# One-hot matrices built chunk by chunk, and weight transposes moved into layer 1 of a graph network

## The edit

The build of the one-hots for layers 0, 1 and the rounds is four instructions, each comparing a row of lane numbers with one number per partition, instead of one comparison of two broadcast operands. The layer 3 keeps its own build. The loads of the four weight matrices and two biases, and the transposes, stand at the beginning of layer 1, before its loop; the blocks go up to four to a PSUM bank, 13 copies instead of 32. `w_ih` is loaded into the place that `w_comb` has later, the others into buffers of their own instead of the ring. The biases' additions stand behind VectorE's loop. The phase `gated_weights` is gone.

```diff
 def build_onehots(dve, K, S, q, cols):
-    dve.tensor_tensor(K["onehot"][:, q], K["iota_row"][:, None, 0:LANES].to_broadcast([128, HALF, LANES]),
-                      K["rec"][:, cols, 1:2].to_broadcast([128, HALF, LANES]), ALU.is_equal).then_inc(S.onehot, 1)
+    lanes = K["rec"][:, cols, 1]
+    for k in range(HALF):
+        last = dve.tensor_scalar(K["onehot"][:, q, k, :], K["iota_row"][:, 0:LANES], lanes[:, k:k + 1], None,
+                                 ALU.is_equal)
+    last.then_inc(S.onehot, 1)
...
+class GatedWeights:
+
+
+    def __init__(self, sb, sem, bank, K, w_ih, w_hh, b_ih, b_hh, l0_w, l1_w):
+        self.K, self.biases = K, (b_ih, b_hh)
+        self.plan = (("w_ih", w_ih, K["w_ih_t"]), ("w_hh", w_hh, K["w_hh_t"]), ("l0_w", l0_w, K["l0_t"]),
+                     ("l1_w", l1_w, K["l1_t"]))
+        self.raw, self.jobs = [], []
+        for name, w, t in self.plan:
+            rows, cols = w.shape[0] // 128, w.shape[1] // 128
+            if name == "w_ih":
+
+                raw = K["w_comb"][:].rearrange("p s g -> p (s g)").rearrange("p (q k) -> p q k", k=w.shape[1])
+            else:
+                raw = sb(name, [128, rows, w.shape[1]])[:]
+            self.raw.append(raw)
+
+            for k in range(cols):
+                for q in range(0, rows, 4):
+                    n = min(4, rows - q)
+                    self.jobs.append(([raw[:, q + j, k * 128:(k + 1) * 128] for j in range(n)],
+                                      t[:, k, q * 128:(q + n) * 128]))
+        self.b_raw = [sb("b_ih", [128, 6]), sb("b_hh", [128, 6])]
+        self.tr = [bank("tr0"), bank("tr1")]
+        self.loaded, self.tr_ok, self.tr_used = sem("w_loaded"), sem("w_tr_ok"), sem("w_tr_used")
+
+    def load(self, nc, sp):
+        for (name, w, t), r in zip(self.plan, self.raw):
+            sp.dma_start(r, w.rearrange("(q p) k -> p q k", p=128)).then_inc(self.loaded, 16)
+        with nc.allow_non_contiguous_dma(reason="a few biases by partition"):
+            for b, r in zip(self.biases, self.b_raw):
+                sp.dma_start(r[:], b.rearrange("(q p) -> p q", p=128)).then_inc(self.loaded, 16)
+
+    def transpose(self, pe):
+        pe.wait_ge(self.loaded, 16 * 6)
+        for n, (blocks, _) in enumerate(self.jobs):
+            if n >= 2:
+                pe.wait_ge(self.tr_used, n - 1)
+            for j, block in enumerate(blocks):
+                last = pe.transpose(self.tr[n % 2][:, j * 128:(j + 1) * 128], block, self.K["ident"][:])
+            last.then_inc(self.tr_ok, 1)
+
+    def keep(self, act):
+        for n, (blocks, dst) in enumerate(self.jobs):
+            act.wait_ge(self.tr_ok, n + 1)
+            act.copy(dst, self.tr[n % 2][:, 0:len(blocks) * 128]).then_inc(self.tr_used, 1)
+
+    def add_biases(self, dve):
+        dve.wait_ge(self.loaded, 16 * 6)
+        dve.tensor_tensor(self.K["b_rz"][:], self.b_raw[0][:, 0:4], self.b_raw[1][:, 0:4], ALU.add)
+        dve.tensor_copy(self.K["b_n"][:, 0, :], self.b_raw[0][:, 4:6])
+        dve.tensor_copy(self.K["b_n"][:, 1, :], self.b_raw[1][:, 4:6])
+
+
+def layer1(nc, K, T, late, bias, w_ih, w_hh, b_ih, b_hh, l0_w, l1_w):
...
             x2_rows = T["x2"].rearrange("(p t) f -> p t f", p=LANES)
+            gated.load(nc, sp)
             late.load(sp, LATE_LAYER)
...
                             sum_half(pe, K, S, prod, turn, 4 * b + n, D, True, scaled=scaled)
+            gated.transpose(pe)
             turns(pe, 0, body)
...
             stage_first(act, K, S, 2, 0)
+            gated.keep(act)
             turns(act, 0, body)
...
-
-
-def gated_weights(nc, K, w_ih, w_hh, b_ih, b_hh, l0_w, l1_w):
-
-    c, sb, sem, bank = phase(nc, "gw")
-    with c:
-        jobs = []
-        plan = (("w_ih", w_ih, K["w_ih_t"]), ("w_hh", w_hh, K["w_hh_t"]), ("l0_w", l0_w, K["l0_t"]),
-                ("l1_w", l1_w, K["l1_t"]))
-
-        raw, at = [], 0
-        ring = K["rows"][:].rearrange("p r w -> p (r w)")
-        for name, w, t in plan:
-            wide = w.shape[0] // 128 * w.shape[1]
-            raw.append(ring[:, at:at + wide].rearrange("p (q k) -> p q k", k=w.shape[1]))
-            at += wide
-            for q in range(w.shape[0] // 128):
-                for k in range(w.shape[1] // 128):
-                    jobs.append((raw[-1][:, q, k * 128:(k + 1) * 128], t[:, k, q * 128:(q + 1) * 128]))
-        b_raw = [sb("b_ih", [128, 6]), sb("b_hh", [128, 6])]
-        tr = [bank("tr0"), bank("tr1")]
-        loaded, tr_ok, tr_used = sem("loaded"), sem("tr_ok"), sem("tr_used")
-        block = c.enter_context(nc.Block())
-
-        @block.sync
-        def _(sp):
-            for (name, w, t), r in zip(plan, raw):
-                sp.dma_start(r, w.rearrange("(q p) k -> p q k", p=128)).then_inc(loaded, 16)
-            with nc.allow_non_contiguous_dma(reason="a few biases by partition"):
-                for b, r in zip((b_ih, b_hh), b_raw):
-                    sp.dma_start(r[:], b.rearrange("(q p) -> p q", p=128)).then_inc(loaded, 16)
-
-        @block.tensor
-        def _(pe):
-            pe.wait_ge(loaded, 16 * 6)
-            for n, (src, _) in enumerate(jobs):
-                if n >= 2:
-                    pe.wait_ge(tr_used, n - 1)
-                pe.transpose(tr[n % 2][:, 0:128], src, K["ident"][:]).then_inc(tr_ok, 1)
-
-        @block.scalar
-        def _(act):
-            for n, (_, dst) in enumerate(jobs):
-                act.wait_ge(tr_ok, n + 1)
-                act.copy(dst, tr[n % 2][:, 0:128]).then_inc(tr_used, 1)
-
-        @block.vector
-        def _(dve):
-            dve.wait_ge(loaded, 16 * 6)
-            dve.tensor_tensor(K["b_rz"][:], b_raw[0][:, 0:4], b_raw[1][:, 0:4], ALU.add)
-            dve.tensor_copy(K["b_n"][:, 0, :], b_raw[0][:, 4:6])
-            dve.tensor_copy(K["b_n"][:, 1, :], b_raw[1][:, 4:6])
+            gated.add_biases(dve)


 def layer2(nc, K, T, late, w, l0_b, l1_b, e_w1, e_b1, rounds):
@@ -1802,10 +1812,10 @@

             scoped(("onehot", [128, ONEHOTS, HALF, LANES]), ("rows", [128, RING, STATE]), ("idx", [128, RING], I32))
             layer0(nc, K, T, late, x, L0_gnn_W_l, L0_gnn_b_l, L0_gnn_W_r, L1_gnn_weight)
-            layer1(nc, K, T, late, L1_gnn_bias)
             scoped(("w_ih_t", [128, 2, GATES]), ("w_hh_t", [128, 2, GATES]), ("w_comb", [128, 2, GATES]),
                    ("l0_t", [128, 3, 256]), ("l1_t", [128, 2, D]), ("b_rz", [128, 4]), ("b_n", [128, 2, 2]))
-            gated_weights(nc, K, L2_gnn_w_ih, L2_gnn_w_hh, L2_gnn_b_ih, L2_gnn_b_hh, L2_gnn_l0_w, L2_gnn_l1_w)
+            layer1(nc, K, T, late, L1_gnn_bias, L2_gnn_w_ih, L2_gnn_w_hh, L2_gnn_b_ih, L2_gnn_b_hh, L2_gnn_l0_w,
+                   L2_gnn_l1_w)
             layer2(nc, K, T, late, L2_gnn_W, L2_gnn_l0_b, L2_gnn_l1_b, L3_gnn_eW1, L3_gnn_eb1, L2_gnn_W.shape[0])
         edge_mlp(nc, K, T, late, sems("edge_row_in", FETCH), L3_gnn_eW1, L3_gnn_eW2, L3_gnn_eb2,
                  L3_gnn_nW1, L3_gnn_nb1, L3_gnn_nW2, L3_gnn_nb2, out)
```

More of the change, by code:

```diff
@@ L914, in _ @@
             turns(dve, 0, body)
-def layer1(nc, K, T, late, bias):
+class GatedWeights:
[42 more added lines that the diff above has]
+        dve.tensor_copy(self.K["b_n"][:, 1, :], self.b_raw[1][:, 4:6])
@@ L928, in layer1 @@
         S = GatherSems(sem, "g")
+        gated = GatedWeights(sb, sem, bank, K, w_ih, w_hh, b_ih, b_hh, l0_w, l1_w)
         loaded, zeros_made, zeroed, scaled = sem("loaded"), sem("zeros_made"), sem("zeroed"), sem("scaled")
```

## The program it belongs to

```python
# layer 0
msg = x[src]; summed = segment_sum(msg, dst, n)
out = (summed / max(cnt, 1)) @ W_l + b_l + x @ W_r          # then scaled to length 1
x = layernorm(x + out)
# layer 1
hw = einsum('ni,rio->rno', x, weight); msg = hw[rel_type, src] * norm
x = layernorm(x + relu(segment_sum(msg, dst, n) + bias))
# layer 2, five rounds ("the rounds"), h has 256 columns
m = h @ Wl; agg = segment_sum(m[src], dst, n)
gi = agg @ w_ih.T + b_ih; gh = h @ w_hh.T + b_hh
h = (1 - z) * tanh(in_ + r * hn) + z * h                     # r, z: sigmoids of sums of gi and gh
# after the rounds: relu(cat([h, x]) @ l0_w.T + l0_b), relu(y @ l1_w.T + l1_b)
# layer 3: an MLP over the edges, summed by src
```

## The kernel as it stood

| | before |
|---|---|
| median of three runs | 15186.51 us (15165.92 to 15198.1) |
| profiled execution, its time | 15163.0 us |
| its span | 15161.3 us |
| TensorE / VectorE / ScalarE / GpSimd busy | 47% / 36% / 15% / 53% |
| granted TensorE clock, mean | 0.768 of full speed |
| one-hot builds (L654) | 1465, 990.5 us busy |
| adds from PSUM (L671) | 5824, 2217.8 us busy |

### Its profile

How to read it: one execution, slowest core, us unless ns; L and a number is a source line. 1 busy time by engine, 2 the same in 40 slices (tenths; PEclk the granted TensorE clock), 3 DMA queues, 4 the chain that set the end, 5 groups by cost and what they waited for, 6 DMA issues and landing times. The chain is left out here.

```text
span 15161.3 us, 162674 instructions
## 1 busy us (share of the span) xinstructions
PE 7056.5 (47%) x41988; PEld 6287.3 (41%) x41989; DVE 5511.7 (36%) x13530; ACT 2299.9 (15%) x7233; POOL 7998.2 (53%) x8248
## 2 busy tenths in 40 slices
PE   0000002333233355555555555555556566668877
PEld 0000002222222255554555455544555456656666
DVE  5335502333233233332333333333333344434444
ACT  0000000111122201110111011100111122224444
POOL 4775275555566554455444544445544555545554
PEclk9999996666556577776777777777777777778888
DMA  1000001112211222232222222222222322221112
GB/s 47 1 2 8 9 7 57 53 53 51 52 49 48 51 76 72 71 73 64 72 73 73 64 73 71 72 58 78 74 72 70 65 72 70 71 53 43 42 41 38
DMA packets 443218, 829.88 MB, mean 55 GB/s; under 512 B 179829, under 2 KB 260694, under 8 KB 442430
## 3 DMA queue, kind: packets, MB, share of 16 engines
q0 software_dynamic: 329728, 718.19, 18.2%
q1 hardware_dynamic: 113339, 109.86, 2.5%
HBM read 739.73 MB, written 87.77 MB: 55 GB/s over the span
## 5 line engine op out<-in xcount | busy, mean ns | idle before, releaser
L600 POOL DMA_INDIRECT rows<-state_table,idx x4160 | 4011.2, 964 | 4061.3 <-ACT idx L589 2595.4
L671 DVE TENSOR_TENSOR agg<-agg,l_prod 128x250 f32 (+2 forms) x5824 | 2217.8, 381 | 5102.3 <-DMA chunk_col<-chunk_tile_table 3113.8
L648 PE MATMUL l_prod<-onehot,rows 128*128 128x125 f32 x16640 | 2817.2, 311 | 2635.1 <-issue 2244.3
L648 PEld LDWEIGHTS l_prod<-onehot,rows 128*128 128x128 f32 x16640 | 2466.3, 220 | 2911.7 <-issue 2561.9
L645 PE MATMUL l_prod<-rows,onehot 128*125 128x130 f32 (+1 forms) x3328 | 717.5, 393 | 2181.5 <-DMA rows<-in_x_dram,idx 1085.5
L645 PEld LDWEIGHTS l_prod<-rows,onehot 128*125 128x125 f32 x3328 | 646.1, 291 | 2232.7 <-issue 1445.7
L1596 POOL DMA_INDIRECT l_gathered<-xcol_table,l_idx x832 | 809.9, 973 | 801.9 <-ACT l_idx L1679 557.9
L600 POOL DMA_INDIRECT rows<-in_x_dram,idx x832 | 800.9, 963 | 711.9 <-ACT idx L589 468.0
L600 POOL DMA_INDIRECT rows<-rel_table,idx x832 | 807.6, 971 | 487.0 <-issue 246.3
L298 POOL DMA_INDIRECT slots_table<-rec_stage,row_stage x784 | 793.9, 1013 | 429.6 <-issue 263.6
L654 DVE TENSOR_TENSOR onehot<-iota_row,rec 128x500 f32<-128x500 f32 x1465 | 990.5, 676 | 39.8 <-issue 24.7
(11 more groups left out here) (267 smaller groups left out, 9774.6 us busy)
## 6 DMA issues: line engine op xcount, KB each, us to landing
rows<-state_table,idx POOLq DMA_INDIRECT x4160
rel_table<-l_relrow SPq DMA_DIRECT2D x50, 500.0 KB
state_table<-l_row SPq DMA_DIRECT2D x200, 125.0 KB
slots_table<-rec_stage,row_stage POOLq DMA_INDIRECT x1312
rows<-in_x_dram,idx POOLq DMA_INDIRECT x832
rows<-rel_table,idx POOLq DMA_INDIRECT x832
l_gathered<-xcol_table,l_idx POOLq DMA_INDIRECT x832
slots_table<-fill SPq DMA_DIRECT2D x8, 936.0 KB, 41.4
```

The costliest lines, as they stand in the source:

```text
L600: pool.indirect_dma_start(out=K["rows"][:, r, 0:width], out_offset=None, in_=table, in_offset=bass.IndirectOffsetOnAxis(ap=K["idx"][:, r:r ...
L648: last = pe.matmul(p[:, s * SLOT:s * SLOT + LANES], K["rows"][:, r, s * D:(s + 1) * D], oh, start=True, stop=True)
L671: dve.tensor_tensor(into, into, of, ALU.add).then_inc(S.added, 1)
```

## Measured

Run time went up by 2.1%.

The change made the kernel slower: 15504.97 us against 15194.49 us (medians of eight runs each), a ratio of 1.0206 with a 95% interval of 1.0195 to 1.0217, about 310 us. The profiled execution of after has a span of 15517.6 us, 356.3 us more than that of before; that is more than 310 us because the profiled one of before (15163.0 us) was faster than its median and that of after (15519.33 us) slower.

The account below looks back on a forecast made before the run. In the rounds neither VectorE nor GpSimd was taken to set the pace; gathers waited for staged indices. From 15186.5 us, minus 24 for the phase that goes, plus 50 for the longer build, gave 15212 us, range 15090 to 15390.

Parts of the forecast that it names:

- The weights' phase goes: Between layer 1 and the rounds: the phase there disappears, saving 24 us, of which 13.15 are the transposes.
- The build's length: One-hot build of each half: four instructions take 0.48 us more, half of it hidden by overlap, so 0.24 us.
- That the longer build counts only at 217 places: Layers 0, 1 and five rounds: added time counts only where TensorE waits for VectorE's adds; about 50 us.
- That VectorE does not set the pace of the rounds: In one round's stretch: TensorE waited only 40.2 us for VectorE's adds, while gathers lost 521.3 us awaiting a staged index.
- That the three more instructions a half need no price: In each half: fetching three more instructions cannot help, but was given no price.
- The way to slower that was named: Over all 1456 builds: a third pay the full 0.48 us, +233 us, ending at 15395 us; chance of slower 0.40.

## Afterwards

### Why the prediction was wrong

The forecast was 15212 us, a difference within 0.2%; measured were 15504.97 us, slower by 2.06%.

**The main cause.** VectorE builds the one-hots of a half, four chunks of edges, with four instructions instead of one, and VectorE's work per half holds up the gathers much more often than the profile's list of waits says. With the weights' move alone the kernel took 0.9981 times the time of before, so the one-hots cost 1.0206 / 0.9981, 2.25%. Most of that is not the longer computing: with four comparisons cut to 32 columns, which took 0.67 us as the single one did, the kernel still took 376 us more than with the weights' move alone, on the same chip. On another chip four such comparisons with fixed columns, which need no address worked out, took 1.0111 times the time of before and with their full 125 columns 1.0162; so the 0.19 us of longer computing is worth about 0.5%. Four comparisons of the old two-source kind took 1.0137. These steps come from several chips and do not add exactly: with addresses but short columns the kernel took 1.0247, more than the whole change. What is shown is that four in place of one cost more than their time. That it is their number as such is not shown: three comparisons of one column ahead of the old build, 0.2 us in all, brought the kernel only to 1.008.

**Step by step.** 
- The weights' phase goes: forecast -24 us. The gap between the last gather of layer 1 and the first of the rounds fell by 21.2 us, and the run with the move alone was 21 us faster by the medians. Right.
- The build's length: forecast 0.24 us more a half. Four took 0.86 us for the one's 0.67, so 0.19 us. Right in size, but by luck: that half of the longer time would be hidden was a guess.
- That the longer build counts only at 217 places, those where the profile puts TensorE's wait down to VectorE's adds (31 in each of seven passes over the chunks): this step failed. 0.24 us at 217 places made 50 us; the one-hot part lost about 330 us (310 and the 21 gained), 0.23 us for each of the 1456 halves in the mean. Already in the trace of before, VectorE's adds of 542 halves fell in stops of GpSimd of over 1 us, in that of after 753. What an added time cost varied: 98% of it in every half for one added comparison of 0.2 us (285 us), about half for three of one column, 28% for the longer columns of the four (78 us of 277). So a share of the halves far above 217 of 1456 pays, and which share is not to be read from a row.
- That VectorE does not set the pace of the rounds, because TensorE seldom waits for it while GpSimd waits for indices: this failed with it. GpSimd's 521.3 us of waiting for an index in the stretch of one round are the end of a chain: ScalarE stages indices once TensorE has used the rows, and TensorE needs VectorE's one-hots and adds. In the whole execution this wait grew from 3304.0 to 3704.5 us.
- That the three more instructions a half need no price: this failed too, and it was the larger part. Four comparisons with no more computing time than one cost 376 us over the weights' move alone. The change has six more instructions a half in the program, three comparisons and three that work out addresses; six increments of a semaphore that nobody reads cost 1.52% over the move alone (1.0133 / 0.9981).
- The way to slower that was named (0.48 us more, paid at a third of the halves, 15395 us) had the direction, and was still 110 us short. It too priced time alone, and the measured 0.19 us would make only 277 us if it were paid in all halves.

**How the releasers misled.** The profile named "issue" for most of TensorE's idle time before its products, and a load of the tile table for most of VectorE's waits before its adds. That load was over before layer 0 began. In the wait that ended at 2946.6 us in the trace of after, TensorE's products are recorded until 2935.1 us, with modelled ends, but TensorE's increments of the semaphore that reports them come at 2946.43 and 2946.52 us, and VectorE goes on 0.03 us after the first. So such a wait is one for TensorE, whose report comes late: 0.44 us after the start of the last product in an undisturbed half, 12 us in the median of such waits of layer 0 in the trace of after and 8 us in that of before. In layer 0 of the trace of after 50 of 51 waits of over 5 us end at such a report.

**What stays open.** Why TensorE reports so late in these waits is not shown, nor why four comparisons shift more of them past GpSimd's burst of gathers in layer 0 and six bare increments do not, though these cost 230 us, most of it in the later stages. In layer 0 the waits that outlast a burst end 2.8 to 3.4 us after its last gather, in the mean of each kernel, which looks as if the gathers held something up; that is not shown either. One candidate is the supply of instructions: the Trainium skill, "Runtime: NRT & Kernel Launch", section "Instruction fetch mechanics", says that an engine fetches its instructions in blocks by DMA, and that a taken branch can force such a fetch before it goes on. The trace speaks against it. It lists instruction packets, first for the whole execution of after, then all queues from 2600 to 3900 us, most of layer 0:

```profile
q8 instruction: 72, 1.18, 0.0%
q14 instruction: 87, 0.71, 0.0%
```

```profile
q0 software_dynamic: 20788, 42.65, 12.8%
q1 hardware_dynamic: 5302, 20.90, 5.1%
```

In those 1300 us VectorE's waits of 15 us come twice in every turn of the loop, and not one instruction packet is recorded, so fetches do not end these waits as far as the trace has them.

### What to carry to other kernels

Before an instruction on an engine with 36% busy time is called free, look at a timeline across the wait of the engine that feeds the loop: if halves run one after the other behind it, added time can count in many of them. Here additions cost between 28% and 98% of what they would if all 1456 halves paid their time. Splitting a broadcast comparison into four short ones is no gain for its own sake: the four took 0.86 us for 0.67, and with the length taken away most of the loss was still there. Where the named releaser of a wait ended long ago, take the wait for unexplained: look for the increment that ended it, and price what you add by a small padded run rather than by the row.

### What the runs showed of the hardware

- The one-source comparison of 125 columns with a number per partition took 291 ns in the mean, the two-source one 283 ns, and four of either 0.86 and 0.88 us. The Trainium skill, "VectorE: DVE Perf Modes", section "What auto-detection actually checks", lets a one-source operation within SBUF run at two elements a cycle, where the outermost dimensions of source and destination are even or equal, and a two-source one of 4-byte elements not. The trace of before agrees at 784 columns, 568 ns for a one-source instruction and 976 for a two-source one; at 125 columns with a number per partition the traces show no gain.
- Four comparisons in a row take less than the sum of their durations: 0.86 us for 4 x 291 ns. Three of one column, 153 ns each, took 0.29 us.
- VectorE's waits of over 5 us in layer 0 end with a late report of TensorE: the increment of its semaphore comes 0.44 us after the start of the last product in undisturbed halves, and 12 us after it in the median of these waits after, 8 us before.
- The long two-source comparison slows gathers that start beside it. In the trace before, a build stands at 2933.79 us and the gather beside it took 1.39 us instead of 0.94:

```profile
2933.79 0.67 DVE L654 TENSOR_TENSOR onehot<-iota_row,rec 128x500 f32<-128x500 f32 x1
...
2933.89 1.39 POOL L600 DMA_INDIRECT rows<-in_x_dram,idx  x1 [0.30 <-issue]
```

  The Trainium skill, "GPSIMD Engine Reference", section "Specifications", says that GpSimd shares its SBUF interfaces with VectorE and contends with its operations on two SBUF inputs; the traces agree. Of the 832 gathers of layer 0, 58 took over 1.05 us before, none with four one-source comparisons and 31 with four two-source ones, the longest of them 1.08 us. With four comparisons, of either kind, GpSimd was busy 7915 to 7933 us over the whole execution instead of 7985 to 8011 us, and this gain of some 80 us was lost in its waits.
